# Head pairs folded side by side, and the three feed-forward matrices quantised in another order, in a decoder layer on one core

**Trace summary.** One profiled execution on the slowest core, in us unless ns is written; L12 is line 12 of the kernel. 1 busy time (PEld: TensorE's weight loads), 2 busy tenths in 40 slices (PEclk: granted clock), 3 DMA queues, 4 the chain that ended last, 5 costly groups with the idle time before them and its releaser, 6 DMA issues.

```text
span 1216.9 us, 15268 instructions
## 1 busy us (share of the span) xinstructions
PE 1070.3 (88%) x4984; PEld 635.1 (52%) x5014; DVE 910.3 (75%) x1536; ACT 554.5 (46%) x1249; POOL 316.1 (26%) x216
## 2 busy tenths in 40 slices
PE   6998975564899999999999999999999999979785
PEld 3556432352347644763476347634773477335444
DVE  3366765557878987889779877987798778856774
ACT  2211224440546354645464546454645465456454
POOL 0115200132420352035213521352135213501000
PEclk9898997686999999999999999999999999989998
DMA  9676883353320342034203520352035103422000
GB/s 372 241 196 168 261 267 132 114 193 71 103 87 13 91 124 87 10 89 131 87 1 87 139 87 1 79 146 87 1 73 152 70 1 92 135 69 69 1 18 18
DMA packets 64579, 126.63 MB, mean 104 GB/s; under 512 B 6385, under 2 KB 39409, under 8 KB 60017
## 3 DMA queue, kind: packets, MB, share of 16 engines
q1 hardware_dynamic: 62480, 110.92, 30.8%
q10 hardware_dynamic: 2016, 14.68, 3.5%
HBM read 71.05 MB, written 20.97 MB: 76 GB/s over the span
## 4 chain that ended last, share of the span: by engine, by line
PE 59%; DVE 22%; issue 8%; ACT 6%; DMA 2%; POOL 2%; SPq 0%; DVEq 0%; ACTq 0%; POOLq 0%
PE bank L470 33%; PE bank L709 4%; DVE work L1516 4%; PE bank L570 4%; PE bank L755 3%; DVE work L1644 3%; PE bank L520 2%; PE bank L630 2%; PE bank L512 2%; DVE work L1643 2%; PE bank L497 2%; ACT work L993 2%; DVE st L1653 1%; POOL work L1919 1%; DVE work L1444 1%
## 5 line engine op out<-in xcount | busy, mean ns | idle before, releaser
L470 PE MATMUL bank<-work,wp 128*128 128x256 f32 (+2 forms) x960 | 226.1, 390 | 6.6 <-DVE work L1444 4.2
L470 PEld LDWEIGHTS bank<-work,wp 128*128 128x128 f32 (+2 forms) x960 | 173.6, 185 | 52.4 <-issue 18.0
L470 PE MATMUL bank<-wf,work 128*128 128x512 bf16 (+1 forms) x770 | 185.2, 391 | 14.3 <-issue 7.1
L1905 POOL TENSOR_TENSOR work<-work 128x1024 f32<-128x1024 f32 x62 | 151.1, 2442 | 129.9 <-DMA work<-work 129.9
L1516 DVE TENSOR_TENSOR_SCAN work<-bank,work 128x256 f32<-128x256 f32 x248 | 166.0, 733 | 16.7 <-POOL work L1905 10.2
L1896 POOL TENSOR_TENSOR work<-work 128x512 f32<-128x512 f32 x64 | 69.6, 1107 | 413.7 <-DVE work L1471 413.7
L470 PEld LDWEIGHTS bank<-wf,work 128*128 128x128 bf16 (+1 forms) x800 | 79.1, 103 | 115.2 <-issue 18.4
L709 PE MATMUL bank<-gv,work 128*128 128x512 f32 x256 | 120.9, 611 | 4.5 <-DMA gv<-v_scratch 2.2
L470 PE MATMUL bank<-gv,work 128*128 128x512 f32 x256 | 116.8, 600 | 0.7 <-ACT work L1099 0.6
L1108 ACT ACTIVATE work<-bank,st 128x64 f32<-128x64 f32 x256 | 76.2, 323 | 75.2 <-DVE st L1577 74.9
L570 PE MATMUL bank<-zx,wp 32*128 32x256 f32 x320 | 67.5, 401 | 16.9 <-DVE work L1471 15.8
(11 more groups left out here) (148 smaller groups left out, 1556.4 us busy)
## 6 DMA issues: line engine op xcount, KB each, us to landing
work<-work SPq DMA_DIRECT2D x248, 128.0 KB, 2.5
gv<-g_scratch SPq DMA_DIRECT2D x16, 1024.0 KB, 7.7
wf<-in_pairs SPq DMA_DIRECT2D x8, 1792.0 KB, 8.9
gv<-v_scratch ACTq DMA_DIRECT2D x14, 1024.0 KB, 5.1
v_scratch<-wf SPq DMA_DIRECT2D x64, 128.0 KB, 2.8
g_scratch<-gv SPq DMA_DIRECT2D x8, 1024.0 KB, 10.7
work<-in_ffn SPq DMA_DIRECT2D x6, 1088.0 KB, 7.3
work<-in_ffn SPq DMA_DIRECT2D x3, 1920.0 KB, 7.1
```

The lines of the kernel that those rows point to most:

```text
L470: last = mm(dst, l, r, start=(n == 0), stop=(n == len(pairs_) - 1), **kw)
L1905: g.tensor_tensor(kv, kv, kT[:, m, :].unsqueeze(1).to_broadcast([P, 4, C]), ALU.mult).then_inc(s["kv_ready"], 1)
```

**Old kernel.**

| | us |
|---|---|
| time, median of 3 runs | 1211.95 (1211.49 to 1212.18) |
| profiled execution, its own time | 1218.99 |
| its span in the trace | 1216.9 |
| TensorE matmul busy | 1070.3 (88%) |
| VectorE busy | 910.3 (75%) |
| ScalarE busy | 554.5 (46%) |
| GpSimd busy | 316.1 (26%) |
| granted TensorE clock, mean | 0.954 of full speed |

**Reference program.**

```python
x = x + rwkv_attention(norm(x))          # 32 heads, a scan over time
x = x + cross_attention(norm(x), ctx)    # 16 heads, ctx is 4 x 64 x 128
x = x + feed_forward(norm(x))            # w_gate, w_up: 2048 x 512, w_down: 512 x 2048

# cross-attention, per head
q_r    = ((hidden_q @ Wq.T) @ w_kc_q) @ W_qr
kv     = kv_c * cos + rotate_half(kv_c) * sin
scores = q_r @ (kv @ W_kr).T
out    = (softmax(scores) @ kv @ w_kc_kv.T) @ Wo.T

# feed-forward weights
scale = 1 / clip(mean(abs(w)), 1e-5)
wq    = clip(round(w * scale), -1, 1) / scale
```

**Modification.** The fold takes another path to V: before, Y = w_kc_kv Wo per head and then V = kv Y; after, t = w_kc_kv^T kv for both heads in one bank, then V = t Wo. The two heads of Q and of G are computed in two halves of the array, without the zero blocks that filled out the operands. The copies of V from PSUM go from VectorE to ScalarE. The weights of a pair are packed in another order, and the first pair is loaded in two parts.

Matrix 0 is loaded in turn zero, where its magnitudes are summed and it is scaled; its clamps and its last pass lie in turn one between the steps of the scan and of the projections. Matrix 1 is loaded to areas that the folds leave free, matrix 2 to the raw area, low columns first. In the second half of turn one VectorE does the blends w, k and v ahead of matrix 1, and ScalarE scales matrix 2.

```diff
-PAIR_PARTS = [("kcq", 3 * 2 * XK), ("wqr", 3 * 2 * XR), ("wq", 2 * D), ("wkr", 2 * XR), ("wkv", 2 * XC), ("wo", 2 * D)]
+PAIR_PARTS = [("wkr", 2 * XR), ("wkv", 2 * XK), ("wo", 2 * D), ("kcq", 3 * 2 * XK), ("wqr", 3 * 2 * XR), ("wq", 2 * D)]
+PAIR_VALUES = sum(w for _, w in PAIR_PARTS[0:3])
...
+        raw_tail = wf32[:, NF * D:3 * NF * D // 2]
+        raw_head = gv[:].rearrange("p u h n -> p (u h n)")
...
+            sp.dma_start(ring[0][:, 0:PAIR_VALUES], pairs[0, :, 0:PAIR_VALUES]).then_inc(s["first_in"], 16)
             load_x(0, 0)
-            sp.dma_start(ring[0], pairs[0]).then_inc(s["ring0_in"], 16)
+            sp.dma_start(ring[0][:, PAIR_VALUES:PAIR_W], pairs[0, :, PAIR_VALUES:PAIR_W]).then_inc(s["ring0_in"], 16)
+            sp.dma_start(ring[1], pairs[1]).then_inc(s["ring1_in"], 16)
...
                     ship(5)
                     ship(6)
-                    sp.wait_ge(s["scanned"], 7)
-                    load_matrix(0, range(1, 3))
+                    sp.wait_ge(s["wq_done"], SETTLED[0, 0])
+                    load_raw(2, 0, 3072, "raw2_low_in")
                     ship(7)
+                    for u in range(2):
+                        sp.wait_ge(s[f"v_out{u}"], 128 * (NPAIR // 2))
+                    load_raw(1, 4096, 8192, "raw1_tail_in")
+                    for u in range(2):
+                        sp.wait_ge(s[f"g_out{u}"], 16 * (NPAIR // 2))
+                    load_raw(1, 0, 4096, "raw1_head_in")
+                    sp.wait_ge(s["wq_done"], SETTLED[0, 7168])
+                    load_raw(2, 3072, 8192, "raw2_high_in")
...
+                    ship(0)
+                    ship(1)
+                    sp.dma_start(wp[:, early:PACK_W], pack[:, early:PACK_W]).then_inc(s["pack2_in"], 16)
+                    sp.wait_ge(s["kv_done"], 1)
+                    load_raw(0, 0, 8192, "raw0_in")
+                    ship(2)
+                    ship(3)
...
                 for h in range(2):
-                    job = use("pair", q, f"y{h}", u)
...
-                    mm(ps[:], wkv[:, h, :], wox[:, h, :], start=True, stop=True).then_inc(done, 1)
+                    last = mm(job.bank[:, C * h:C * h + B * XL], wkv[:, h, :], kvT, start=True, stop=True)
...
-                group(ps[:], [(mp[u][:, h, :], wq[:, h, :]) for h in range(2)]).then_inc(done, 1)
+                for h in range(2):
+                    last = mm(job.bank[64 * h:64 * h + 64, :], mp[u][:, XR * h:XR * h + XR], wq[:, h, :], start=True, stop=True,
+                              tile_position=(0, 64 * h))
...
-                        mm(ps[:], kvT[:, bp * P:bp * P + P], ysb[u][:, h, :], start=True, stop=True).then_inc(done, 1)
+                    mm(job.bank[:], vlow[u][:, C * h + bp * P:C * h + bp * P + P], wox[:, h, :], start=True, stop=True
...
-                    mm(ps[:], qtr[u][:, c * P:c * P + P], krd[u].rearrange("p b n -> p (b n)"),
-                       start=True, stop=True).then_inc(done, 1)
+                            last = mm(job.bank[:, C * a:C * a + C], qtr[u][64 * h:64 * h + 64, c * P:c * P + P],
+                                      krd[u][64 * h:64 * h + 64, :], start=True, stop=True, tile_position=(64 * h, 0))
...
                 if quantize_now:
-                    magnitudes(1)
+                    magnitudes(1, range(4, 8))
+                    magnitudes(1, range(0, 4))
+                    deviation(n, sk, "b", 2, 0)
                 if fold_now:
                     fold(2)
+                    magnitudes(0, range(0, 6))
...
+                if quantize_now:
+                    scaled_raw(2, LAST_RAW[0:2])
                 if ahead:
                     f_decayed(p)
                 if quantize_now:
-                    magnitudes(2)
+                    scaled_raw(2, LAST_RAW[2:4])
...
                 if quantize_now:
+                    scale_shift(p, sf, "f", 1, 0)
+                    clamped(0, 4096, 8192)
                     fold(4)
...
+                if quantize_now:
+                    settle(0, 0, 3072)
                 if scan:
                     f_scaled(n)
+                if quantize_now:
+                    settle(0, 3072, 7168)
+                    fold(7)
+                    settle(0, 7168, 8192)
...
-                if quantize_now:
-                    total(0)
-                    quantize(0, range(0, 3))
...
-                if quantize_now:
-                    total(1)
-                    quantize(1, range(0, 1))
...
                 if quantize_now:
-                    quantize(1, range(1, 3))
+                    for u in range(2):
+                        ve.wait_ge(s[f"v_out{u}"], 128 * (NPAIR // 2))
+                    total(1)
+                    scale_shift(n, sk, "b", 2, 0)
+                    quantize(1, 0, 2048)
+                    quantize(1, 2048, 4096)
...
+                if fold_now:
+                    total(0)
+                    scaled_raw(0, 0, 8192)
+                if quantize_now:
+                    quantize(1, 4096, 6144)
+                    stats(number(coming), coming)
...
                 if quantize_now:
+                    quantize(1, 6144, 8192)
                     total(2)
-                    quantize(2, range(0, 1))
-                if coming:
+                    last_quantized(0)
+                    last_quantized(1)
+                elif coming:
                     stats(number(coming), coming)
+                if fold_now:
+                    clamped(0, 0, 4096)
...
-                if quantize_now:
-                    quantize(2, range(2, 3))
-                if ahead:
                     f_outputs(p, ahead[1], 1)
+                if quantize_now:
+                    last_quantized(2)
+                    last_quantized(3)
```

More of the change, by code:

```diff
@@ L189, in decoder_layer, with raw_cols @@
         gst = [gv[:, u, :, :] for u in range(2)]
[L190 to L200, removed]
+        raw = area(BK, 8192)
+        raw_tail = wf32[:, NF * D:3 * NF * D // 2]
+        raw_head = gv[:].rearrange("p u h n -> p (u h n)")
+        mags = area(TM, 512).bitcast(BF16)
+        def raw_cols(m, lo, hi):
+            if m != 1:
+                return raw[:, lo:hi]
+            return raw_head[:, lo:hi] if hi <= 4096 else raw_tail[:, lo - 4096:hi - 4096]
+        S0 = BK + 8192
+        krd = [area(S0 + 256 * u, 256) for u in range(2)]
+        qtr = [area(S0 + 512 + 512 * u, 512) for u in range(2)]
+        mp = [area(S0 + 1536 + 128 * u, 128) for u in range(2)]
+        kvT = area(S0 + 1792, B * XL)
+        assert S0 + 1792 + B * XL <= WORK
+        kv1, kv2 = (area(BK + 7168 + B * XL * a, B * XL) for a in range(2))
+        cin = area(BK + 7680, 2 * B * XL).rearrange("p (a n) -> p a n", a=2)
+        vlow = [wf32[:, 2 * PAIR_W + 4096 + 512 * u:2 * PAIR_W + 4096 + 512 * u + 512] for u in range(2)]
+        assert 2 * PAIR_W + 4096 + 1024 <= 3 * NF * D // 2
         def part(u, name):
@@ L211, in vrep @@
             first = isinstance(n, int) and n == 0
-            if u % 4 == 2 and first:
-                flat = xs[:, 1, :, :].rearrange("p i n -> p (i n)")
+            if u % 2 == 0 and first:
+                flat = xs[:, u % 4 // 2, :, :].rearrange("p i n -> p (i n)")
             else:
-                flat = area({0: SL if first else XQ, 1: MIX, 2: HT, 3: MIX + 1024}[u % 4], 1024)
+                flat = area({0: XQ, 1: MIX, 2: HT, 3: MIX + 1024}[u % 4], 1024)
             return flat.rearrange("p (c t) -> p c t", c=4)
@@ L233, in decoder_layer @@
         am = usual_scale.am
-        asum = st[:, 176:184]
+        asum = [st[:, 224 + 8 * m:232 + 8 * m] for m in range(3)]
         primed = st[:, 198:199]
-        wvm = st[:, 64:192].rearrange("p (c n) -> p c n", c=KC)
+        wvm = area(RB, 128).rearrange("p (c n) -> p c n", c=KC)
         wm = st[:, 164:167]
@@ L419, in turn @@
                     ship(6)
-                    sp.wait_ge(s["scanned"], 7)
-                    load_matrix(0, range(1, 3))
+                    sp.wait_ge(s["wq_done"], SETTLED[0, 0])
+                    load_raw(2, 0, 3072, "raw2_low_in")
                     ship(7)
-                if quantize_now:
+                    for u in range(2):
[6 more added lines that the diff above has]
+                    load_raw(2, 3072, 8192, "raw2_high_in")
                     sp.wait_ge(*read_out("front", n, "wo", 1))
                     load_x(*coming)
[L426 to L432, removed]
+                    for half in range(2):
+                        sp.wait_ge(s["wq_done"], SETTLED[1, 2048 * half])
+                        load_g(0, range(half, half + 1))
                 if cross_now:
@@ L443, in turn @@
                     load_x(*coming)
[L444 to L445 removed]
+                    ship(0)
[5 more added lines that the diff above has]
+                    ship(3)
                 if ahead:
[L447 removed]
+                    repeat_values(number(ahead), range(0, 4), k)
                 if back:
@@ L471, in group, with fold_values, values @@
```

(148 more changed lines are left out.)

199 lines of the change are left out of this document (96 added, 103 removed).

**Effect.** Run time went down by 4.3%.

| | before | after |
|---|---|---|
| time, median of 4 runs each | 1211.85 us (1211.49 to 1212.18) | 1160.4 us (1156.44 to 1160.9) |
| ratio, 95% interval | | 0.957 (0.955 to 0.959) |
| profiled execution, its own time | 1218.99 us | 1160.59 us |
| span in the trace | 1216.9 us | 1158.8 us |

A forecast was written before the change was run, and what follows sets the result against it. It put the large cost in the second half of turn one, where VectorE quantises the matrices in sequence and TensorE is starved. Terms 32 + 4 + 8 = 44 us gave about 1168 us, between 1148 and 1188.

The forecast's parts named there:

- Matrix 0 out of the way: Second half of turn one: matrix 0, on VectorE from 199.12 to 213.60 us before, is already done there.
- No more waiting for sums: Second half of turn one: blends run at once and hide matrix 1's 7.51 us load; eight sums, about 1.18 us each, followed it.
- Scaling on ScalarE: Second half of turn one: ScalarE doing matrix 2's scale pass spares VectorE another 4 to 5 us.
- The 1 to 6 us that the prediction set aside: Turn one, loss: ScalarE awaits matrix 1 and its sums before the tanh; matrix 0's last pass precedes the attention's scaling.
- The net of this half: Second half of turn one: most of 31 us off the chain, plus scaling gain, less 1 to 6 us; about 32 us.
- The folds: Eight folds: Y from 1.77 to about 0.9 us, Q shorter; about 1.3 us each, 10 us, some 8 on the chain.
- Turn zero: First fold waits 9.37 us for all its weights; with the first part alone it starts some 4 us earlier.
- its worst case: ScalarE stalls in turn one, matrix 0's load delays turn zero's folds: 44 us and 5 more lost, 1217 us; slower 0.03.

**Why the time fell by 51 us, and where the prediction was right and wrong.**

The main cause is the second half of turn one, where the feed-forward matrices are quantised: it shrank from 79.9 to 47.1 us, 32.8 us. VectorE's work there fell by 14.9 us and its idle time by 17.9 us: matrix 0's passes are gone from it, and matrices 1 and 2 are loaded and summed by about the time that VectorE comes to them.

- **Matrix 0 out of the way.** The prediction said that matrix 0's passes, 14.5 us, leave the second half. With its sums and passes put back there, the half grew by 15.3 us. Right in kind and size.
- **No more waiting for sums.** Before, VectorE stood 23.5 us in front of two totals, 13.7 us for matrix 1 and 9.8 us for matrix 2, since each matrix could be loaded and summed only when the one before had left the raw area; 1.5 us of that is left. The prediction counted matrix 1's 7.5 us load and 9.5 us of sums, 17 us, as hidden behind the blends. That was too much: the load ended 8.1 us into the half and half of the sums lay behind it, while the blends filled 5.4 us. Matrix 1's total came 21.9 us sooner, so beside matrix 0's 14.5 us this term gave about 7 us. For matrix 2's wait, 9.8 us, the prediction had no term. Early loading and the order of the steps are both needed. With matrix 1's load held back behind matrix 0 (and matrix 0's work late), 8.7 us of the half came back and the time rose by 7.2 us; with the blends behind matrix 1, 15.7 us came back and the time rose by 13.2 us.
- **Scaling on ScalarE.** The prediction had 4 to 5 us for it in this half. The scaling that VectorE did there before took 2.2 us, and now it stood 2.3 us for ScalarE to do it, so in this half the term shows no gain; two passes of 1.35 us more were spared behind it. A kernel with this alone was not tried. The 1 to 6 us that the prediction set aside, for what waits behind matrix 1 in ScalarE's order and behind matrix 0's last pass, can't be read off as one number: ScalarE stood 7.4 us for matrix 1's load, most of it ahead of this half, and TensorE 2.3 us for the sums.
- **The net of this half.** Predicted 32 us, measured 32.8. The mechanism was right, but the number was luck in part: matrix 2's 9.8 us, not counted, stood in for what the hidden load and ScalarE's scaling did not give.
- **The folds.** The prediction took about 1.3 us off each fold, from Y and Q alone. This term was too small: it left out that G shrinks too, from 3.60 to 2.00 us. One fold's share fell by 0.91 us (Y), 0.71 us (Q) and 1.6 us (G), less 0.25 us that V took more, about 3.0 us. Eight times that is 24 us, where the prediction had 10. The new folds alone (with V's copies on ScalarE, the repacked weights and the old quantisation) made the kernel 14 to 22 us faster (1190.6 us) and left the second half of turn one as it was, within 1.3 us. The Trainium skill, TensorEngine Tiling (Array Packing), section "Overview", gives up to twice the rate where a matmul's contraction is 64 or less and the array is split in two; the trace agrees as far as it goes, with 3.60 us to 2.00 us, a factor of 1.8.
- **Turn zero.** The prediction had the first fold start some 4 us earlier and the folds of turn zero shorter, and put both into the sum. In the changed kernel turn zero ended only 0.65 us earlier. This step failed. The gain was there at first: the first matmul came 3.5 us earlier (8.65 for 12.12 us), and the third fold's G ended 11.9 us earlier. The new folds alone ended turn zero 17.5 us earlier; ScalarE's sums of matrix 0 gave that back, because they stand in its order ahead of the copies for fold 3 and wait 10.02 us for the 4 MB to land. With as many sums taken over data that are there already (which leaves out matrix 0's true mean), turn zero ended 12.5 us earlier and the kernel took 1148.3 us, 12.1 us less than the changed kernel. The prediction named ScalarE's order as a danger for turn one; for turn zero it named, in its worst case, only that the load delays the folds' transfers, and its sum had nothing for either there.
- **So the forecast of 1168 us was near the 1160.4 us by misses that offset each other:** folds worth more than twice what it allowed, and a turn zero that kept almost nothing of them. In the first half of turn one, where nothing took the folds' share back, the trace shows 21.0 us, against the 4 us or so that the sum had for it. The new folds alone won 15.2 us of it. The place of matrix 0's passes did nothing there (72.3 us without them, 72.6 with them), and the rest, fold 7's new place among it, was not tried by itself.
- **An irony of the change.** Doing matrix 0 early is worth 15.3 us in turn one and costs about 12 us in turn zero: with its work put back late, the kernel took 1162.7 us, only 2.3 us more. As the change stands, it is the areas of matrix 1 and the blends in front that carry the second half's net gain, not the early matrix 0. Without ScalarE's wait the early matrix 0 would be worth some 14 us (1148.3 us, without its true mean, against 1162.7).

What stays open: why single executions of the kernel with the new folds alone ran from 1184.5 to 1195.7 us, with granted clocks from 0.957 down to 0.949. Only the shortest was traced, 6 us under the median, and of the kernel before only one that took 7 us more than its median; together that is 13 of the 34 us by which their two traces differ, and it makes every stage uncertain by a few us.

**What to carry to other kernels.**

Moving work to an engine that is mostly idle is free only if it waits for nothing there: look at what stands behind it in that engine's order, and put a step that waits for a large transfer behind every step that another engine needs sooner. Where one buffer chains load, sum and passes of several operands, count the idle time in front of each reduction's result: a second area for the next operand, with other ready work put into the gap, gave more here, net, than moving a whole operand to an earlier stage, where its sums held up another engine. And in a sum over a rearranged matmul, cost every operand whose rows or columns become fewer, not only those whose number falls.

**What the runs showed of the hardware.**

G in matmuls of 64 rows by 256 columns in float32 took 2.00 us a fold where the same result in 128 rows with zero blocks took 3.60 us. The trace shows the two halves at work at once: the matmuls start in pairs, 6 to 7 ns apart, a pair about every 0.22 us, while matmuls of 256 columns on one strip of 32 rows start every 0.22 us one at a time. The order of the two heads in the program hardly mattered: 2.00 us with the halves alternating at every matmul, 2.10 us with them alternating at every second one. I had expected that to cost 1.4 us a fold; the trace shows most of the matmuls still start in pairs, 13 to 14 ns apart, one pair with a matmul of either head.

In the 8 us up to 63 us TensorE was busy throughout, and its granted clock was 1.00 (2.4 GHz). In the 9.2 us of idle time that followed it was 0.59 on average, and in the 5.6 us of matmuls behind them 0.50 (1.2 GHz); from 80.4 to 90 us it was 1.00 again. At the lower level four matmuls of 128 x 512 took 3.78 us, against 1.98 us for the same four before the gap; so the gap cost more than its length.

VectorE's passes over 2048 columns of matrix 1 took 1.23 to 1.28 us each while GpSimd was idle. The five that GpSimd's work (197.2 to 200.3 and 205.2 to 211.6 us) overlapped took 1.74, 2.00, 1.74, 2.00 and 3.25 us. No run was made to test the cause.
